# First weights issued by ScalarE, prefix copied by VectorE, B and C rows projected ahead of z, three B rows broadcast from SBUF

## The edit

ScalarE instead of SyncE issues the loads of layer 0's `ip` and `cw`, as its first instructions. VectorE instead of ScalarE copies the prefix from PSUM into H. ScalarE computes A behind the first square, and the first drive input (psV) ahead of the first decay. In every step the B and C rows (and the input of dt) are projected and evacuated ahead of both halves of z, and TensorE's reductions of pieces 1 and 2 stand at other places among them. In step 0, SyncE broadcasts the first three rows of B from F in SBUF, one DMA per row, behind the store of F and ahead of the wait for it; the other rows go through DRAM as before.

```diff
@@ -46,7 +46,7 @@
 DTROW = BC
 
 
-U_RMS, U_XI, U_Z, U_XP, U_DT = 0, 1, (3, 4), 5, 6
+U_RMS, U_XI, U_XP, U_Z, U_DT = 0, 1, 3, (4, 5), 6
 NU = 8
 
 
@@ -131,6 +131,10 @@
 
             return U * NPOOL + POOL_PIECES.index(i) + 1
 
+        def rows_in(g, U):
+
+            return 16 * (U + (SIZES[0] if g == 0 else 1))
+
         def flat(t, n):
             return t[:, 0:n * T].rearrange("p (n t) -> p n t", t=T)
 
@@ -147,8 +151,9 @@
                 sp.dma_start(dst, src).then_inc(small_in, 16)
 
             def weights(l):
-                for dst, src in ((ip[:, l], dram["ip"][l]), (cw[:, l], dram["cw"](l))):
-                    sp.dma_start(dst, src).then_inc(front_in[l], 16)
+                if l > 0:
+                    for dst, src in ((ip[:, l], dram["ip"][l]), (cw[:, l], dram["cw"](l))):
+                        sp.dma_start(dst, src).then_inc(front_in[l], 16)
                 for dst, src in ((Wxp[:, l], dram["xp"][l]), (Wdt[DTROW:DTROW + DR + 1, l], dram["dtw"][l]),
                                  (Wop[:, l], dram["op"][l])):
                     sp.dma_start(dst, src).then_inc(proj_in[l], 16)
@@ -158,10 +163,13 @@
                 t0 = first_needed(f)
                 sp.wait_ge(proj_evac, f * NU + U_XP + 1)
                 sp.dma_start(dram["bc"][f], F[0:BC, :]).then_inc(rows_stored, 16)
+                if f == 0:
+                    for n in range(SIZES[0]):
+                        sp.dma_start(Bb[:, n, :], F[n:n + 1, :].unsqueeze(1).broadcast_to([1, P, T])).then_inc(b_in[0], 16)
                 sp.wait_ge(rows_stored, 16 * (f + 1))
                 ahead = 1 if f else 2
                 for g in range(NG + ahead):
-                    if g < NG:
+                    if g < NG and f + g > 0:
                         n0, n = STARTS[g], SIZES[g]
                         if f >= 1:
 
@@ -211,7 +219,7 @@
 
                 h, n0, n = PIECES[i]
                 k = pdrives(U, i) - 1
-                pool.wait_ge(b_in[i % NG], 16 * (U + 1))
+                pool.wait_ge(b_in[i % NG], rows_in(i % NG, U))
                 pool.wait_ge(dtu_ready, U * NH + h + 1)
                 if k >= PRING:
 
@@ -277,18 +285,17 @@
 
         @block.scalar
         def _(act):
+            for dst, src in ((ip[:, 0], dram["ip"][0]), (cw[:, 0], dram["cw"](0))):
+                act.dma_start(dst, src).then_inc(front_in[0], 16)
             act.wait_ge(pre_mm, 1)
             nc.scalar.activation(pre, psP[0][:, 0:B * SC], ACT.Silu).then_inc(pre_act, 1)
-            act.wait_ge(pre_mm, 2)
-            nc.scalar.activation(H[:, :, 0:SC], psP[1][:, 0:B * SC].rearrange("p (b t) -> p b t", t=SC),
-                                 ACT.Copy).then_inc(pre_act, 1)
             nc.scalar.preload_act_table_set("natural_log_exp_and_others")
 
-            act.wait_ge(consts_set, 1)
-            act.wait_ge(small_in, 16 * 3)
-            nc.scalar.activation(A[:], A[:], ACT.Exp).then_inc(a_exp, 1)
-            act.wait_ge(a_exp, 1)
-            nc.scalar.activation(A[:], A[:], ACT.Copy, scale=-1.0).then_inc(a_ready, 1)
+            def decay_rates():
+                act.wait_ge(small_in, 16 * 3)
+                nc.scalar.activation(A[:], A[:], ACT.Exp).then_inc(a_exp, 1)
+                act.wait_ge(a_exp, 1)
+                nc.scalar.activation(A[:], A[:], ACT.Copy, scale=-1.0).then_inc(a_ready, 1)
 
             def evac(f, q, out, func=ACT.Identity, t0=0, **kw):
                 act.wait_ge(proj_done, f * NU + q + 1)
@@ -325,12 +332,13 @@
                     act.wait_ge(g_ready, (f - 1) * NH)
                 for h in range(NH):
                     evac(f, U_XI + h, u[:, par, h, :], ACT.Silu, bias=ch[:, l, CH_BIAS + h:CH_BIAS + h + 1])
+                if f >= 1:
+
+                    act.wait_ge(rows_stored, 16 * f)
+                    act.wait_ge(b_in[0], rows_in(0, 0))
+                evac(f, U_XP, F[0:XPW, :])
                 for h in range(NH):
                     evac(f, U_Z[h], sz[:, par, h, t0:], ACT.Silu, t0)
-                if f >= 1:
-
-                    act.wait_ge(rows_stored, 16 * f)
-                evac(f, U_XP, F[0:XPW, :])
                 nc.scalar.preload_act_table_set("softplus")
                 if f >= 2:
 
@@ -383,12 +391,14 @@
                 act.wait_ge(fin_ln, j + 1)
                 nc.scalar.activation(frs, frs, ACT.Exp, scale=-0.5).then_inc(fin_rs, 1)
 
-            act.wait_ge(a_ready, 1)
+            act.wait_ge(consts_set, 1)
             square(0)
+            decay_rates()
             rstd(0)
             front_out(0)
+            drive_input(0, 0)
+            act.wait_ge(a_ready, 1)
             decay(0, 0)
-            drive_input(0, 0)
             decay(0, 1)
             for U in range(STEPS):
                 f = U + 1
@@ -443,7 +453,7 @@
             def drive(U, i):
 
                 h, n0, n = PIECES[i]
-                dve.wait_ge(b_in[i % NG], 16 * (U + 1))
+                dve.wait_ge(b_in[i % NG], rows_in(i % NG, U))
                 dve.wait_ge(v_ready, U * NH + h + 1)
                 if U * NP + i >= 2:
 
@@ -490,6 +500,9 @@
                 nc.vector.tensor_scalar(XN[:, fb], fxc, vec[:, V_B:V_B + 1], None, ALU.add)
 
 
+            dve.wait_ge(pre_mm, 2)
+            nc.vector.tensor_copy(H[:, :, 0:SC], psP[1][:, 0:B * SC].rearrange("p (b t) -> p b t", t=SC)
+                                  ).then_inc(pre_act, 1)
             dve.wait_ge(small_in, 16 * 3)
             dve.wait_ge(front_in[0], 16 * 2)
             nc.vector.tensor_tensor(cw[:, 0], ip[:, 0, 0:DI].unsqueeze(1).broadcast_to([P, DC, DI]), cw[:, 0],
@@ -638,9 +651,9 @@
             keep_warm(2)
             in_x(0, 0)
             in_x(0, 1)
+            x_proj(0)
             in_z(0, 0)
             in_z(0, 1)
-            x_proj(0)
             dt_proj(0, 0)
             dt_proj(0, 1)
 
@@ -659,11 +672,11 @@
                 if f < STEPS:
                     in_x(f, 0)
                     in_x(f, 1)
+                    reduce(U, 1)
+                    x_proj(f)
                     in_z(f, 0)
-                    reduce(U, 1)
+                    reduce(U, 2)
                     in_z(f, 1)
-                    x_proj(f)
-                    reduce(U, 2)
                     dt_proj(f, 0)
                     dt_proj(f, 1)
                 else:
```

## The computation

```python
# B_, S_, D_, L_, DI_, DS_, DC_, DR_ = 2, 64, 128, 4, 256, 16, 4, 8 (S_ is 256 as called)
p = silu(prepend_cond @ pre_w1) @ pre_w2            # 64 prefix tokens
h = concatenate([p, x], axis=1)                     # 320 tokens
for l in range(L_):
    h = h + mamba_block(rmsnorm(h, norm_w[l]), ...)

def mamba_block(x, ...):
    xi, z = split(einsum("bsd,ed->bse", x, ip_w), 2)
    xi = silu(conv1d(xi, cw) + cb)                  # 4 taps, depthwise
    dt, Bm, Cm = split(einsum("bse,fe->bsf", xi, xp_w), [DR_, DR_ + DS_])
    dt = softplus(einsum("bsr,er->bse", dt, dtp_w) + dtp_b)
    dA = exp(dt[..., None] * A)
    dBu = dt[..., None] * Bm[:, :, None, :] * xi[..., None]
    # scan over tokens: h = da * h + dbu ; y = sum over DS_ of h * c
    y = (ys + xi * Dp) * silu(z)
    return einsum("bse,de->bsd", y, op_w)
```

## Baseline

| | us |
|---|---|
| median of 3 runs | 478.56 (477.35 to 493.06) |
| profiled execution, its own time | 476.35 |
| profiled execution, span of the slowest core | 474.6 |
| spans of the 8 cores | 468.0 to 474.6 |

### Its profile

How to read it: one execution, slowest core, us unless ns; L and a number is a source line. 1 busy time by engine, 2 the same in 40 slices (tenths; PEclk the granted TensorE clock), 3 DMA queues, 4 the chain that set the end, 5 groups by cost and what they waited for, 6 DMA issues and landing times. The chain is left out here.

```text
span 474.6 us, 5305 instructions; the slowest of 8 cores (468.0 to 474.6 us)
## 1 busy us (share of the span) xinstructions
PE 404.0 (85%) x1656; PEld 264.4 (56%) x1656; DVE 354.3 (75%) x380; ACT 269.0 (57%) x624; POOL 297.4 (63%) x192
## 2 busy tenths in 40 slices
PE   7707989898899889899899677399999989999876
PEld 3304565465456556556566555275665656656565
DVE  1057998998999998999989998906566534758644
ACT  4586587586595786695776771121633333545324
POOL 0046999899999998999995994710333422433120
PEclk9956999999999999999899798599999979999999
DMA  5099395493597780870950950014000000000000
GB/s 135 3 205 305 75 278 192 100 302 128 148 249 228 151 297 3 190 254 3 208 191 6 233 165 1 0 45 177 1 0 2 0 1 1 1 0 1 2 0 22
DMA packets 22195, 51.05 MB, mean 108 GB/s; under 512 B 3060, under 2 KB 10968, under 8 KB 22168
## 3 DMA queue, kind: packets, MB, share of 16 engines
q1 hardware_dynamic: 22168, 50.72, 38.8%
HBM read 50.13 MB, written 0.59 MB: 107 GB/s over the span
## 5 line engine op out<-in xcount | busy, mean ns | idle before, releaser
L232 POOL TENSOR_TENSOR hs<-hs,Cb 128x960 f32<-128x960 f32 (+1 forms) x96 | 180.9, 1910 | 21.7 <-DVE hs L471 20.4
L607 PE MATMUL psY<-hs,eye 128*128 128x320 f32 (+1 forms) x512 | 147.8, 440 | 0.6 <-POOL hs L232 0.6
L471 DVE TENSOR_TENSOR_SCAN hs<-dA,psB 128x960 f32<-128x960 f32 (+1 forms) x72 | 131.5, 1843 | 0.0
L607 PEld LDWEIGHTS psY<-hs,eye 128*128 128x128 f32 x512 | 101.3, 201 | 43.7 <-issue 7.1
L451 DVE TENSOR_TENSOR psB<-Bb,psV 128x960 f32<-128x960 f32 (+1 forms) x72 | 72.9, 1012 | 24.5 <-DMA Bb<-bc_rows 18.4
L370 ACT ACTIVATE dA<-dt,A 128x319 f32<-128x319 f32 x184 | 85.5, 546 | 0.0
L802 POOL TENSOR_TENSOR pr<-pr,rinv 128x512 f32<-128x512 f32 x32 | 33.5, 1047 | 72.3 <-DVE rinv L1277 72.3
L220 POOL TENSOR_TENSOR dB<-Bb,dtu 128x960 f32<-128x960 f32 x24 | 53.3, 2221 | 10.8 <-DMA Bb<-bc_rows 10.7
L471 DVE TENSOR_TENSOR_SCAN hs<-psB,dB 128x960 f32<-128x960 f32 x24 | 51.6, 2151 | 3.5 <-ACT psB L370 3.4
L1138 ACT ACTIVATE pr<-at_S,nmax 128x256 f32<-128x256 f32 x64 | 29.7, 472 | 25.7 <-DVE nmax L1271 25.7
L873 PE MATMUL at_S<-k,q 64*128 64x256 f32 x128 | 36.2, 413 | 3.2 <-ACT pr L1138 2.3
(11 more groups left out here) (167 smaller groups left out, 532.8 us busy)
## 6 DMA issues: line engine op xcount, KB each, us to landing
Bb<-bc_rows SPq DMA_DIRECT2D x40, 480.0 KB, 10.0
Cb<-bc_rows SPq DMA_DIRECT2D x30, 480.0 KB, 12.8
Cb<-bc_rows SPq DMA_DIRECT2D x10, 384.0 KB, 12.8
cw<-in_cw SPq DMA_DIRECT2D x4, 512.0 KB, 13.9
Bb<-bc_rows SPq DMA_DIRECT2D x8, 160.0 KB, 13.4
ip<-in_ip SPq DMA_DIRECT2D x4, 256.0 KB, 12.3
wq<-in_wq SPq DMA_DIRECT2D x2, 512.0 KB, 10.3
wo<-in_wo SPq DMA_DIRECT2D x2, 512.0 KB, 12.5
```

The costliest lines, as they stand in the source:

```text
L232: nc.gpsimd.tensor_tensor(hs[:, r, 0:n, t0:], hs[:, r, 0:n, t0:], Cb[:, U % 2, n0:n0 + n, t0:], ALU.mult).then_inc(z_done, 1)
L471: nc.vector.tensor_tensor_scan(hs[:, (U * NP + i) % HRING, 0:n].rearrange("p n t -> p (n t)"), decays, drive, 0.0, ALU.mult, ALU.add).then ...
L607: last = nc.tensor.matmul(psY[:, t0:T], eye[:], hs[:, (U * NP + i) % HRING, m, t0:], start=False, stop=(n0 + m == NS - 1))
```

## Expected

VectorE and GpSimd together bound about 48 to 272 us; the start could gain 2 + 0.8 + 1 = 3.8 us. With 3.5 carried through and 0 to 1 more, 478.56 us becomes 474.6, between 471.0 and 478.5.

## Measured

Run time went up by 3.5%.

| | before | changed |
|---|---|---|
| median, us | 485.81 (4 runs) | 495.02 (4 runs) |
| ratio, 95% interval | | 1.0348 [1.0296, 1.0400] |
| profiled execution, its own time, us | 476.35 | 495.37 |
| profiled span, slowest core, us | 474.6 | 493.6 |
| first scan starts at, us | 30.52 | 47.37 |

Two runs of the kernel before (493.06 and 496.15 us) and one of the changed kernel (511.47 us) were over 1.5% above the fastest run of their kernel and count as slow; the ratio leaves them out, and is therefore larger than that of the medians. It rests on two runs of the kernel before (477.35 and 478.56 us). Beside the experiments further down, the kernel before took 477.83 to 483.07 us (mean 480.9) in six more runs; against these the changed kernel's mean of 494.6 us is 2.9% more.

What follows compares the result with a forecast made beforehand.

Steps and rivals of the forecast that it cites:

- Three rows from SBUF let the first drive start early: Start of step 0: B rows taken from SBUF let the first drive product begin early; no size of its own.
- Freed of the first group's bytes the second load gains about 1 us: Start: the second drive's load through DRAM, without the first group's bytes, gains about 1 us more.
- The order argument behind it: Start: VectorE runs the second drive before the first scan, and that drive still needs a load through DRAM.
- ScalarE's issue brings the weights forward and is worth 2 us: Start: cw about three microseconds earlier, the square about 1.5; counted as 2 us, not 3, because other loads compete.
- B and C can start where u ends: 0.8 us: Start: the B and C projection begins at 18.25 us instead of 19.04, bringing the store of F 0.8 us forward.
- In the steady stretch it has almost nothing to give: About 48 to 272 us: with VectorE and GpSimd nearly always busy, earlier B rows or reordered z gain almost nothing.
- The way to the slow side that the prediction named: Seven overlapped steps: dt and last decays 1.5 us later; VectorE waiting 1 us each gives 482 us; no separate chance.
- the 0.03 given to a loss of over 2%: Whole kernel: chance 0.03 of being slower by over 2%, beside 0.94 for within 2%.
- the sum of 3.8 us gained at the first scan: Start: 2 us from weights, 0.8 from the store of F and 1 from the second drive's load move the first scan.

## Review

### Why the prediction was wrong

**The main cause.** The change made the kernel 3.5% slower (494.6 us, the mean of three runs, against 478.0), and most of that is the three B rows of the first step that are broadcast out of SBUF. Each of the three DMAs reads one row from one partition 128 times; together they moved 3 x 160 KB in 19.6 us, 25 GB/s, and the first scan started at 47.37 us instead of 30.52. With these rows alone sent through DRAM again, all else kept, the first scan started at 33.43 us, 13.9 of the 16.9 us sooner, and the kernel took 481.4 us, which is 1.0011 [0.9964, 1.0059] of the kernel before in runs made beside it. The cause is narrowed to the source by two more kernels, one run each. With the same three one-row DMAs reading from DRAM the rows landed in 8.1 us together. With the same number of bytes in the same pieces read from 128 partitions of SBUF each row landed 2.2 us after its issue; read from one partition, with only one such row in the kernel, it took 7.6 us. So neither the small DMAs nor SBUF as a source is slow by itself.

The Trainium skill says ("SBUF — State Buffer", Door 1: the DMA port swizzle) that DMA bandwidth depends on how many of the 16 SBUF ports the partitions reach; it puts partitions 0 to 3 on one port and gives 27.6 GB/s measured for 1 MiB on these partitions. The rows of the disputed DMAs lie on partitions 0 to 2, and the trace agrees: 27 GB/s from 30 to 40 us. Whether the port, the partition or the repeated reading of the same bytes is the unit was not tried.

**"Three rows from SBUF let the first drive start early."** This is the step that failed: the prediction put the length of the three broadcasts at nothing, without a reason, and looked only at the way through DRAM that they save. They took 19.6 us. The first drive (the product of the B rows with dt*u that the first scan reads) started at 43.06 us instead of 28.22. The trace of the kernel before could not have given the rate, since no DMA there reads one SBUF partition repeatedly. It should have been a named rival with a wide price.

**"Freed of the first group's bytes the second load gains about 1 us."** No gain is seen even where the broadcast is fast. With the source spread over 128 partitions the first scan came 10.6 us after the store of F (the tile of B and C rows), against 9.7 us in the kernel before and 10.2 us in the changed kernel with these rows through DRAM. The order argument behind it held: VectorE has the second drive ahead of the first scan, and that one waits for DRAM.

**"ScalarE's issue brings the weights forward and is worth 2 us."** Wrong in sign: a second, smaller failed step. The weights did land sooner (cw at about 7.3 us, 6.1 us after its issue, where it had been about 11.3), but the prefix inputs that SyncE loads at the same time came later: 64 KB of them took 6.2 us to land instead of 2.9, and the first matmul on them started at 7.95 us instead of 5.16. VectorE's fold (the product of ip and cw that makes the first projection's weights), held by the prefix copy that now stands ahead of it, ran at 10.23 us, only 1.1 us sooner. TensorE had been idle for 2.6 us ahead of the prefix matmuls; behind them two warm-up matmuls (matmuls that only keep TensorE busy) took 3.62 us where they had taken 1.88, ahead of the sum of squares, and the norm moved from 12.51 to 15.54 us. With the weights behind the prefix inputs again (and the rows through DRAM) the norm was at 12.17 us. The prediction had named this competition for bytes and taken off 1 us for it; it took the whole gain and made the norm 3.0 us later than before. The Trainium skill says ("DMA: Bandwidth & Descriptors", Issuing engines are not separate DMA queues) that DMAs issued by ScalarE and SyncE run on the same 16 DMA engines and interleave. The trace agrees: the inputs on SyncE's queue came into use 2.8 us later.

**"B and C can start where u ends: 0.8 us."** Right: from the end of the second u (the convolution's output) to the evacuation of F it was 2.09 us before and 1.38 after, 0.7 us less.

**"In the steady stretch it has almost nothing to give."** Right: four overlapped steps took 136.55 us before, 137.05 us with the change, and 136.59 us with the new order of projections but neither the SBUF rows nor the early weights. The way to the slow side that the prediction named, decays late in every step, did not happen. The slow side came by another way, and the 0.03 given to a loss of over 2% had no broadcast in it.

So the sum of 3.8 us gained at the first scan became 16.9 us lost (30.52 to 47.37 us), and as the steps behind keep their pace, the end moved with it. What is left of the change without the two DMA parts measured 0.9977 [0.9923, 1.0030]: no gain that can be told from none. In its trace the first scan stands at 32.12 us, 1.6 us later than before the change. The 1.5 us by which the squares came sooner went to the wait for the weights, since the norm stands behind VectorE's fold (12.17 us against 12.51), and the first projection then took 6.27 us instead of 4.58, at a granted clock of 0.66 instead of 1.00 from 12 to 17 us, after 2.0 us of idle TensorE instead of 1.0. That this idle time brought the clock down is likely, and was not tried.

### What to carry to other kernels

Price a broadcast by its source as well as by its bytes: one SBUF partition read 128 times gave 25 GB/s here, and for three rows the way through DRAM, store and wait included, was quicker (7.4 us from the store to the first drive, against 20). Read the DMA busy share together with GB/s: 0.85 busy at 27 GB/s was a stall. Bytes issued earlier on another queue pushed back the small loads that the first instructions wait for (7.95 us instead of 5.16). At the start of a chain, ask which of its inputs comes last: here the squares moved by 1.5 us and the scan gained nothing, because the weights did not move with them.

### What the runs showed of the hardware

- From issue to landing, a row of 160 KB took 7.6 us when read from one SBUF partition (one such row in the kernel) and 2.2 us when read from 128 partitions; three rows from one partition each took 19.6 us together.
- The three broadcasts held what followed them in the queue: the load of the second group, issued at 27.95 us, took 18.3 us to land, and SyncE's issue of it and the next occupied 12.15 us. With the three rows read from 128 partitions the same load was issued at 25.71 us and in use at 33.02, and the two issues occupied 1.09 us.
- Two warm-up matmuls of 512 columns (four records) took 3.62 us after a start with 2.6 us of idle time, against 1.88. In the kernel with the rows through DRAM and the weights on ScalarE's queue, where they took 3.62 us too, the granted clock from 11 to 14 us was 0.50, the lower of the two levels; the changed kernel's record says 1.00 for that stretch at the same duration. The duration and the recorded clock do not fit together there, and no run says why.
